# Attention steps in another order: scaled weights, earlier context, long and short tiles by turns

### What does this kernel compute?

```python
# N = layernorm(x); 8 heads; 96 keys are picked for each query
c_kv, k_r = N @ W_dkv, N @ W_kr              # 32 and 32 channels a key
I = einsum(relu(q_i @ k_i.T), idx_w)         # index score of each query and key
I = where(local 64 keys, inf, I); I = where(key > query, -inf, I)
idx = top_k(I, 96)                           # 64 local keys and 32 far ones
key, value = gathered by idx, rotated by the rank of the pick
attn = softmax((q_c @ k_c + q_r @ k_r) * scale)
x = x + (attn @ value) @ W_out
```

### Which lines change?

Five things change together. (1) The order of the tiles: a table takes them from both batch items by turns, short and long. (2) GpSimd no longer builds diagonal matrices; it multiplies the exponentials P in place by the inverse sums, and TensorE turns P against the plain identity. (3) In a substep TensorE turns the weights of the substep before first, ahead of the scores, and attends for them in the same substep, behind its gathers; before, it turned them at the end of the substep and attended one substep later. ScalarE follows the same order. (4) VectorE takes the inverse of the sums ahead of its one-hot and pick work in the same quarter of a substep. (5) The buffer of the first keys exists once for each batch item, and the wait of the queue on its reader is gone.

```diff
+ORDER = ((0, 0), (1, 0), (0, 1), (1, 7), (0, 2), (1, 6), (0, 3), (1, 5),
+         (0, 4), (1, 4), (0, 5), (1, 3), (0, 6), (1, 2), (0, 7), (1, 1))
 def place(i):
-    return i // TILES, i % TILES
+    return ORDER[i]
+def token_tile(i):
+    b, k = place(i)
+    return TILES * b + k
...
-def attended(i, p):
-    tile, pair = (i - 1, 3) if p == 0 else (i, p - 2)
-    return [(tile, pair)] if tile >= 0 and pair >= 0 else []
+def weighed(i, p):
+    return [(i, p - 1)] if i >= 0 and p >= 1 else []
...
-        chead = sb("chead", [HEAD_KEYS, C], F32)
+        chead = [sb(f"chead{i}", [HEAD_KEYS, C], F32) for i in range(B)]
...
-            def divisors(i, p):
+            def divide(i, p):
                 u = PAIRS_B * i + p
+                w = SPAN if p in far_pairs(i) else HEAD_KEYS
                 pool.wait_ge(inverted, u + 1)
-                if u >= 2:
-                    pool.wait_ge(a_filled, A_AT[("PT", *step_place(u - 2))] + 1)
-                pool.tensor_tensor(diag[u % 2][:, :, :], ident.unsqueeze(1).broadcast_to([128, 2, 128]),
-                                   small[u % 2][:, 3, :].unsqueeze(2).broadcast_to([128, 2, 128]),
-                                   ALU.mult).then_inc(diag_ready, 1)
+                pool.tensor_tensor(P[u % 2][:, :, 0:w], P[u % 2][:, :, 0:w],
+                                   small[u % 2][:, 3, :].unsqueeze(2).broadcast_to([128, 2, w]),
+                                   ALU.mult).then_inc(divided, 1)
...
 (VectorE)
+                        if i >= 0 and p < 4 and g == 1:
+                            invert(i, p)
                         if 0 <= nn < NT and p - 1 in chunks(nn):
                             one_hot(nn, p - 1, g)
...
-                        if i >= 0 and p < 4 and g == 1:
-                            invert(i, p)
...
             def weights_turned(i, p):
-                pe.wait_ge(diag_ready, u + 1)
+                pe.wait_ge(divided, u + 1)
                 for k in range(2):
-                    last = pe.matmul(o[0:w, 128 * k:128 * k + 128], P[u % 2][:, k, 0:w], diag[u % 2][:, k, :],
-                                     start=True, stop=True)
+                    last = pe.transpose(o[0:w, 128 * k:128 * k + 128], P[u % 2][:, k, 0:w], ident)
                 if far:
                     for k in range(2):
-                        last = pe.matmul(o[:, 256 + 128 * k:384 + 128 * k], P[u % 2][:, k, WIN:SPAN],
-                                         diag[u % 2][:, k, :], start=True, stop=True)
+                        last = pe.transpose(o[:, 256 + 128 * k:384 + 128 * k], P[u % 2][:, k, WIN:SPAN], ident)
...
 (TensorE, one substep)
+                    for tile, pair in weighed(i, p):
+                        weights_turned(tile, pair)
                     if i >= 0 and p < 4:
                         scores(i, p)
-                    for tile, pair in attended(i, p):
-                        attend(tile, pair)
                     if 0 <= n < NT and p in chunks(n):
                         gather(n, p)
...
-                    if i >= 0 and p >= 1:
-                        weights_turned(i, p - 1)
+                    for tile, pair in weighed(i, p):
+                        attend(tile, pair)
                     for tile, chunk in turned(i, p):
                         gathered_turned(tile, chunk)
```

More of the change, by code:

```diff
@@ L481 @@
 PICKS = (2, 1, 1, 2, 1, 1, 0, 0, 1, 1, 0, 0, 1, 1, 0, 0)
+ORDER = ((0, 0), (1, 0), (0, 1), (1, 7), (0, 2), (1, 6), (0, 3), (1, 5),
+         (0, 4), (1, 4), (0, 5), (1, 3), (0, 6), (1, 2), (0, 7), (1, 1))
 def place(i):
-    return i // TILES, i % TILES
+    return ORDER[i]
+def token_tile(i):
+    b, k = place(i)
+    return TILES * b + k
 def width(i):
-    k = i % TILES
+    k = place(i)[1]
     return 128 if k == 0 else 128 * k + 64
@@ L499, in chunks @@
 def chunks(n):
-    return range(4) if n % TILES else range(LOCAL // 32, 4)
+    return range(4) if place(n)[1] else range(LOCAL // 32, 4)
 def key_tiles(n, p):
-    return range(n % TILES + (p >= 2))
+    return range(place(n)[1] + (p >= 2))
 def turned(i, p):
@@ L531, in plan @@
         for p in range(5):
+            a_tasks += [("PT", *at) for at in weighed(i, p)]
             if i >= 0 and p < 4:
                 a_tasks.append(("S", i, p))
-            for tile, pair in attended(i, p):
-                a_tasks.append(("ctx", tile, pair))
             if 0 <= n < NT and p in chunks(n):
@@ L550, in plan @@
                 a_tasks += [("QT", n, h) for h in range(2)]
-            if i >= 0 and p >= 1:
-                a_tasks.append(("PT", i, p - 1))
+            a_tasks += [("ctx", *at) for at in weighed(i, p)]
             for tile, chunk in turned(i, p):
                 a_tasks += [("GT", tile, 2 * chunk + g) for g in range(2)]
-    a_tasks.append(("ctx", NT - 1, PAIRS_B - 1))
     v_tasks.append(("out", NT - 1))
@@ L612, in attn_loop @@
         QT = sb("QT", [96, 128, HEADS], F32)
-        diag = [sb(f"diag{i}", [128, 2, 128], F32) for i in range(2)]
         P = [sb(f"P{i}", [128, 2, SPAN], F32) for i in range(2)]
@@ L629, in attn_loop @@
         win_loaded = [sem(f"win_loaded{i}") for i in range(2)]
-        head_loaded = sem("head_loaded")
+        head_loaded = [sem(f"head_loaded{i}") for i in range(B)]
         g_rotated = sem("g_rotated")
@@ L634, in attn_loop @@
         inverted = sem("inverted")
-        diag_ready = sem("diag_ready")
+        divided = sem("divided")
         vlink = sem("vlink")
@@ L641, in far_pairs @@
         def far_pairs(i):
-            return range(PAIRS_B) if i % TILES else range(LOCAL // (2 * BLK), PAIRS_B)
+            return range(PAIRS_B) if place(i)[1] else range(LOCAL // (2 * BLK), PAIRS_B)
         def step_place(u):
@@ L660, in _ @@
                     if k == 0:
-                        if b:
-                            sp.wait_ge(a_emptied, A_AT[("ctx", n - TILES, PAIRS_B - 1)] + 1)
-                        sp.dma_start(chead[:, :], cpad[b, 64:64 + HEAD_KEYS, :]).then_inc(head_loaded, 16)
+                        sp.dma_start(chead[b][:, :], cpad[b, 64:64 + HEAD_KEYS, :]).then_inc(head_loaded[b], 16)
                     for m in range(WIN // BLK):
@@ L672, in _ @@
                     sp.dma_start(muq[n % 2][:, :, :].rearrange("p h r -> p (h r)"),
-                                 muq_dram[n, :, :]
+                                 muq_dram[token_tile(n), :, :]
                                  ).then_inc(muq_loaded[n % 2], 16)
@@ L682, in _ @@
                     for p in chunks(m):
[L683 to L687, removed]
+                        before = [j for j in range(m) if p in chunks(j)]
+                        if before:
+                            sp.wait_ge(hot_ready, C_AT[(before[-1], p)] + 1)
                         part = slice(1024 * p, 1024 * (p + 1))
@@ L717, in queries @@
                 dst = QN[:, :, 32 + 32 * k:64 + 32 * k]
-                rotate(dst, muq[n % 2], TILES * k + n % TILES, HEADS).then_inc(q_rotated, 1)
+                rotate(dst, muq[n % 2], TILES * k + place(n)[1], HEADS).then_inc(q_rotated, 1)
                 pool.wait_ge(q_rotated, 2 * n + k + 1)
@@ L740, in _ @@
                     if i >= 0 and p < 4:
-                        divisors(i, p)
+                        divide(i, p)
                     if n < NT and p in chunks(n):
@@ L805, in _ @@
                 for p in range(5):
+                    for tile, pair in weighed(i, p):
+                        weights_out(tile, pair)
                     if i >= 0 and p < 4:
                         exps(i, p)
-                    for tile, pair in attended(i, p):
-                        context_out(tile, pair)
                     if p == 4 and 0 <= n < NT:
@@ L831, in _ @@
                                   ring(key)[0:96, :].rearrange("c (h t) -> c t h", h=4))
-                    if i >= 0 and p >= 1:
-                        weights_out(i, p - 1)
+                    for tile, pair in weighed(i, p):
+                        context_out(tile, pair)
                     for tile, chunk in turned(i, p):
@@ L837, in _ @@
                             empty(("GT", tile, q), GT[:, q * 512:(q + 1) * 512], ring(("GT", tile, q))[0:64, :])
-            context_out(NT - 1, PAIRS_B - 1)
         @blk.vector
@@ L869, in add_scores @@
                 w = width(i)
-                link(dve.tensor_tensor(I[:, w - 128:w], I[:, w - 128:w], (late if i % TILES else early)[:, :], ALU.add))
+                link(dve.tensor_tensor(I[:, w - 128:w], I[:, w - 128:w], (late if place(i)[1] else early)[:, :], ALU.add))
             def pick(i, r, part):
@@ L916, in invert @@
                 if u >= 2:
-                    dve.wait_ge(diag_ready, u - 1)
+                    dve.wait_ge(divided, u - 1)
                 dve.reciprocal(small[u % 2][:, 3, :], small[u % 2][:, 2, :]).then_inc(inverted, 1)
@@ L922, in out @@
                 o = ring(("out", i))
-                dve.tensor_tensor(x_out[:, i, :], x[:, i, :], o[:, 0:D], ALU.add).then_inc(v_emptied, 1)
```

(16 more changed lines are left out.)

### What did one profiled run look like?

How to read it: one execution, slowest core, us unless ns; L and a number is a source line. 1 busy time by engine, 2 the same in 40 slices (tenths; PEclk the granted TensorE clock), 3 DMA queues, 4 the chain that set the end, 5 groups by cost and what they waited for, 6 DMA issues and landing times. The chain is left out here.

```text
span 1281.8 us, 26909 instructions
## 1 busy us (share of the span) xinstructions
PE 1137.7 (89%) x8783; PEld 930.6 (73%) x8783; DVE 1052.5 (82%) x2056; ACT 645.4 (50%) x1581; POOL 516.5 (40%) x902
## 2 busy tenths in 40 slices
PE   3899999999764899898998899889986899999997
PEld 3688888887453677777887677779864688888885
DVE  5699999999568889987748789897317799999997
ACT  3455555555562555444445455534454455555554
POOL 2133433332003666634646466556513133323331
PEclk9899999999855899988999899899995999999999
DMA  2576677664123111101011111101000767777763
GB/s 52 117 149 148 144 154 155 149 146 87 44 74 97 34 41 42 33 17 41 25 38 46 41 41 42 35 10 40 9 1 17 157 145 145 147 155 152 152 143 85
DMA packets 90584, 107.40 MB, mean 84 GB/s; under 512 B 58048, under 2 KB 73600, under 8 KB 82304
## 3 DMA queue, kind: packets, MB, share of 16 engines
q1 hardware_dynamic: 90496, 106.23, 36.6%
HBM read 101.59 MB, written 4.60 MB: 83 GB/s over the span
## 5 line engine op out<-in xcount | busy, mean ns | idle before, releaser
L260 ACT ACTIVATE silu_f<-bank 128x512 f32<-128x512 f32 x264 | 157.9, 598 | 248.4 <-PE bank L401 248.4
L192 POOL CAST whi_f<-raw_f 128x256 fp32r<-128x256 f32 (+1 forms) x132 | 73.5, 557 | 356.9 <-issue 269.9
L399 PE MATMUL bank<-xhi_f,whi_f 128*128 128x512 f32 x528 | 210.9, 399 | 1.5 <-issue 1.5
L401 PE MATMUL bank<-xhi_f,wlo_f 128*128 128x512 f32 x528 | 210.7, 399 | 0.0
L400 PE MATMUL bank<-xlo_f,whi_f 128*128 128x512 f32 x528 | 209.6, 397 | 0.0
L348 DVE TENSOR_TENSOR act_f<-gated_f,mask_f 128x512 f32<-128x512 f32 x256 | 182.7, 714 | 29.4 <-DMA mask_f<-mask_dram_f 14.1
L353 DVE TENSOR_TENSOR alo_f<-act_f,ahi_f 128x512 fp32r<-128x512 f32 x264 | 199.9, 757 | 0.4
L338 DVE TENSOR_TENSOR gated_f<-silu_f,bank 128x512 f32<-128x512 f32 x256 | 174.4, 681 | 3.4 <-PE bank L401 1.1
L269 ACT ACTIVATE ahi_f<-act_f 128x512 fp32r<-128x512 f32 x264 | 165.0, 625 | 20.2 <-DVE act_f L348 17.0
L894 DVE TENSOR_SCALAR hot<-idxb,keyno 128x1024 f16<-128x1024 f16 x256 | 142.7, 601 | 0.1
L1028 PE MATMUL bank<-ctab,hot 128*128 128x128 f16 x2048 | 130.5, 224 | 12.6 <-DVE G L938 9.7
(11 more groups left out here) (194 smaller groups left out, 2052.1 us busy)
## 6 DMA issues: line engine op xcount, KB each, us to landing
mask_f<-mask_dram_f SPq DMA_DIRECT2D x128, 512.0 KB, 6.2
idxb<-idx_dram SPq DMA_DIRECT2D x60, 256.0 KB, 3.7
raw_f<-n_ffn_expert_gate_k_dram SPq DMA_DIRECT2D x64, 64.0 KB, 5.8
raw_f<-in_ffn_expert_up_k_dram SPq DMA_DIRECT2D x64, 64.0 KB, 5.5
raw_f<-n_ffn_expert_down_k_dram SPq DMA_DIRECT2D x64, 64.0 KB, 5.1
muq_dram<-qsp SPq DMA_DIRECT2D x4, 512.0 KB, 3.5
muq<-muq_dram SPq DMA_DIRECT2D x16, 128.0 KB, 2.2
cwin<-cpad SPq DMA_DIRECT2D x80, 16.0 KB, 1.7
```

What stands on the lines that cost most here:

```text
L260: act_e.activation(silu[m % 2][:, :], gate_ps[m % 2][:, :], ACT.Silu).then_inc(silu_done, 1)
L399: pe.matmul(out, whi[slot][:, i, :], hi, start=first, stop=False)
L401: return pe.matmul(out, wlo[slot][:, i, :], hi, start=False, stop=last)
```

### How fast was the old version?

| what | value |
|---|---|
| time, median of 3 runs | 1284.75 us (1283.52 to 1287.45) |
| profiled execution, its own time | 1283.64 us |
| profiled execution, span | 1281.8 us |
| TensorE matmul (PE) busy | 1137.7 us, 89% |
| VectorE (DVE) busy | 1052.5 us, 82% |
| ScalarE (ACT) busy | 645.4 us, 50% |
| GpSimd (POOL) busy | 516.5 us, 40% |
| sums of the attention tiles written back (line 923) | from 452.4 to 961.0 us of the span |

### Faster or slower?

The edit cost 3.2% of the run time.

The changed kernel took 1326.9 us (median of 4 runs, 1323.93 to 1327.79), the kernel before 1284.88 us (median of 4, 1283.52 to 1287.45): a ratio of 1.0321 with a 95% interval of 1.0297 to 1.0344. It is 42 us slower. The span of the profiled execution went from 1281.8 to 1322.2 us, and TensorE's mean granted clock from 0.938 to 0.908.

A forecast was written before the change was run, and what follows sets the result against it. TensorE and VectorE were taken to bound the loop by turns. Tile order 0, identity turns 0 and waits 12 us, less 0 to 5 us for the product, gave about 10 us gained: 1274 us, range 1250 to 1300 us.

The forecast's parts named there:

- waits count as a gain of 12 us: Attention loop: of the idle times of TensorE, VectorE and GpSimd, 12 us were counted as shortening the path.
- The wait for the queries' load: GpSimd's 77.4 us wait for the queries' load, said to make the divisors late and now to be released a substep earlier.
- The order of the tiles, counted as 0: Attention loop: the new tile order fills the seam between batch items but removes no work, counted as 0.
- The estimate by the longer engine in each step: Attention loop: summing the longer of TensorE and VectorE in each step gave about 536 us before, 538 us after.
- Turning by the identity: Transposing the weights on TensorE: said to save nothing, 316 ns a turn against 295 ns by the diagonal.
- The product on GpSimd, 0 to 5 us: GpSimd multiplies 416 elements a row, not 256: perhaps 0.15 us more in each of 64 substeps, costing 0 to 5 us.
- The way to end slower: Turn heading the substep: a late product holds scores, VectorE; clock 0.83; 1.3 us in 16 steps, 1305 us; slower 0.28.

### Why was the prediction wrong?

The forecast was 1274 us, faster by some 10 us; the kernel came out at 1326.9 us, slower by 42 us.

The main cause of the outcome: in each substep TensorE turns (transposes) the weights first and attends for them in the same substep, so work that doesn't need the weights (scores, gather) waits behind GpSimd's product. TensorE stood still 75.2 us before the turn where it had been 12.3 us, and VectorE 132.8 us before the minimum of the scores where it had been 67.5 us. The changed kernel with only the old order of the substep took 1271.06 us, 56 us less. Between these two kernels, over the attention loop, 22 us are idle time of TensorE and 30 us the same 5748 matmuls taking longer (496.0 us busy at a granted clock of 0.88, 466.4 at 0.93).

- **The step that failed: waits count as a gain of 12 us.** The forecast took the idle times before the turn, the context's weights and the minimum as what the new order would shorten. Of these only the wait before the context shrank (11.3 to 1.4 us before its matmuls, 24.2 to 11.1 before its weight loads). The others grew by 63 and 65 us, overlapping each other. What should have been compared is how long GpSimd's result (diagonals before, products after) had been finished when TensorE used it: 1.75 us in the median before, 0.06 us after. A whole stretch of scores, context and gather had hidden a chain of minimum, exponentials, inverse and product, and the move spent that stretch. The Trainium skill, in "PSUM — Partial Sum Buffer", section "Engine vs sequencer instructions", says that the queues of ScalarE, VectorE and GpSimd are strictly first in, first out, and that matmuls start in program order; the 2.65 us in which TensorE stood before a turn with ready scores behind it agree.
- **The wait for the queries' load was misread.** The forecast took 77.4 us on GpSimd as a wait met again and again, which made the divisors late. The group of the kernel before, taken from 405 us on:

```profile
L706 POOL TENSOR_TENSOR tmp<-muq,trig 128x128 f32<-128x128 f32 x124 | 62.6, 534 | 2.4
```

The idle time is 2.4 us: the 77.4 us are one single wait, for the loop's first load, which ends at 401 us. The changed kernel has it too, 74.4 us. Nothing was to be had there.

- **The order of the tiles, counted as 0, was a gain.** Alone it made the kernel before 11 us faster (1272.2 against 1283.6 us), and without it the changed kernel took 1337.8 us. The estimate by the longer engine in each step gave 536 us for the loop before and 538 us after; it missed these 11 us.
- **Turning by the identity was said to save TensorE nothing.** It took half the instructions: 248 of 300 to 314 ns in place of 496 of 287 to 295 ns, 54.8 us busy in place of 82.3. The forecast compared the means (316 ns is that of another transpose, of the queries) and left out the counts. On the path nothing of it shows: the kernel with product, identity and early inverse in the old substep order took 1271.1 us, that with the tile order alone 1272.2 us. The three were not measured apart.
- **The product on GpSimd, 0 to 5 us.** It grew by 0.25 us (643 to 893 ns), not 0.15; where there is slack it costs nothing that its two companions don't give back, by the same two kernels.
- **The way to end slower was named and under-priced.** A late product holding scores and VectorE was put at 1305 us, above the forecast's own range of 1250 to 1300 us, with a chance of 0.28 for ending slower. The mechanism is what the traces show, the lower clock with it; 1.3 us a step was too little, since each of four substeps of a step pays: 63 us more idle time before 64 turns are about 1 us each. Over the whole loop the clock fell from 0.95 to 0.88; in which steps was not read.

What stays open: with only the scores moved ahead of the turn the kernel took 1313 us, so 42 of the 56 us hang on the turn ahead of the gather and the context in the same substep. The two were not taken apart. With the turn alone moved to the head of the substep in the kernel before, the time rose from 1283.6 to 1405.3 us, so the turn's place is enough to lose by; how much the context's place adds stays open.

### What carries over to other kernels?

Before work is moved ahead on an engine that runs in program order, read how long its input has lain ready when it is used now; that slack, and not the idle time before it, is what the move spends. If the input comes round through three other engines, put into the gap what doesn't need it: the order scores, context of two substeps back, gather, turn was 56 us better than turn, scores, gather, context, with the same work. Where busy time differs between two kernels with the same instructions, look at the granted clock before calling a loss idle time. An engine's idle total over a window that begins before its loop can be one long first wait; take the window again without its start before calling it recurring.

### What did the runs show of the hardware?

The granted clock followed TensorE's waits. In the four kernels with the turn ahead of the scores the mean over the whole program was 0.908 (changed), 0.902 (tiles in sequence), 0.900 (late inverse) and 0.893 (the kernel before with the turn at the head), and 0.906 with the scores ahead of it but turn and context still early; in the three with the old substep order it was 0.938 (before), 0.936 (new order of tiles alone) and 0.927 (the changed kernel with the old substep order). The same score matmul took 268 ns in the mean before and 295 ns after. So part of the idle time is paid twice, as the matmuls behind it run in part at the lower of the two levels, 1.2 and not 2.4 GHz: with the same 5748 matmuls in the loop TensorE was busy 466.4 us at 0.93 and 496.0 us at 0.88. The Trainium skill, in "TensorE: Matmul & The Clock Gate", section "What's actually happening", says that the gate is set by how busy the array has been of late; these means agree. How many of the 42 us are clock was not measured by itself; as an estimate, TensorE was busy 5.5 us longer although its turns were busy 27.5 us less, so the rest of its work took 33 us longer.

A float32 transpose by the identity takes one matmul instruction where the product with a diagonal matrix takes two of the same length (median 273 to 286 ns against 273 to 275 ns). The Trainium skill, in "TensorE: Matmul & The Clock Gate", section "Terms", gives `transpose_mode` as 4 times faster for float32; here busy time fell by a factor of 82.3 / 54.8 = 1.5, with part of the matmuls at the lower clock, and no run here shows whether these turns are in that mode.
